# Attention's maximum pass: the causal mask moves from TensorE matmuls to a fused VectorE instruction

### What does this kernel compute?

```python
scores = jnp.einsum('bqhd,bkhd->bhqk', q, k)
scores = scores + jnp.einsum('bqr,bkr->bqk', q_rope, k_rope)[:, None]
scores = scores / scale
causal = jnp.triu(jnp.ones((Tt, Tt), dtype=bool), k=1)
scores = jnp.where(causal[None, None], -jnp.inf, scores)
w = jax.nn.softmax(scores, axis=-1)
attn = jnp.einsum('bhqk,bkhd->bqhd', w, v).reshape(Bb, Tt, D_MODEL)
```

### What does the change do?

VectorE adds the mask and takes the maximum in one instruction per query tile. `causal` holds zeros and, in its last 128 columns, the triangle; `masked` takes the instruction's full-width output, which nothing reads. The maxima are negated when the transposed block is copied. Units go by head: tiles 0 and 1 in one bank, tile 2, tile 3; a group has units -1 to 11. Unit -1 shares a slot with unit 0. The core of the diff:

```diff
-        maskq = sb("maskq", [P, P], BF16)
+        causal = sb("causal", [P, T])
+        masked = sb("masked", [P, 2, T], BF16)
...
-        N_MX = 12 * NG
+        MX_G = 3 * GH + 1
+        N_MX = MX_G * NG
...
@@ VectorE @@
                 def maximum(b, g, j, first):
...
-                        ins = nc.vector.tensor_copy(nmaxT[:], bank[0:GH * TT, 0:P])
-                    elif j == 0:
-                        ins = nc.vector.tensor_reduce(to[:, :, 0], bank[:].rearrange("p (h k) -> p h k", h=GH),
-                                                      AX_X, ALU.max, negate=True)
-                    elif j < 3:
-                        h = 2 * (j - 1)
-                        ins = nc.vector.tensor_reduce(to[:, h:h + 2, 1], bank[:].rearrange("p (h k) -> p h k", h=2),
-                                                      AX_X, ALU.max, negate=True)
-                    elif j < 7:
-                        ins = nc.vector.tensor_reduce(to[:, j - 3, 2:3], bank[:, 0:3 * P], AX_X, ALU.max, negate=True)
-                    else:
-                        ins = nc.vector.tensor_reduce(to[:, j - 7, 3:4], bank[:], AX_X, ALU.max, negate=True)
-                    ins.then_inc(mx_free, 1)
+                        nc.vector.tensor_scalar(nmaxT[:], bank[0:GH * TT, 0:P], -1.0, None, ALU.mult).then_inc(mx_free, 1)
+                        return
+                    hq, part = j // 3, j % 3
+                    at = 0
+                    if not (first and g == 0 and j < 2):
+                        dve.wait_ge(mx_free, use - 1)
+                    dve.nop(nofuse=True)
+                    for i in ((0, 1), (2,), (3,))[part]:
+                        n = P * (i + 1)
+                        last = nc.vector.tensor_tensor_reduce(masked[:, (g + j) % 2, at:at + n], bank[:, at:at + n], causal[:, T - n:T], 1.0, MASKED,
+                                                              ALU.add, ALU.max, nmax[:, g % 2, hq, i:i + 1])
+                        at += n
+                    last.then_inc(mx_free, 1)
...
-                        for unit in range(3 * hq - 1, 3 * hq + 2):
+                        for unit in range(3 * hq - (hq == 0), 3 * hq + 3):
...
@@ TensorE @@
                 def maximum(b, g, j, first):
...
-                        n = P * (i + 1)
-                        for k, hq in enumerate(heads):
-                            slot = GH * g + hq
-                            nc.tensor.matmul(out[:, k * n:(k + 1) * n], qs[0:KC, slot, i * P:(i + 1) * P],
-                                             ks_hi[0:KC, slot, 0:n], start=True, stop=False)
-                            last = nc.tensor.matmul(out[:, (k + 1) * n - P:(k + 1) * n], identb[:], maskq[:],
-                                                    start=False, stop=True)
+                        slot = GH * g + j // 3
+                        at = 0
+                        for i in ((0, 1), (2,), (3,))[j % 3]:
+                            n = P * (i + 1)
+                            last = nc.tensor.matmul(out[:, at:at + n], qs[0:KC, slot, i * P:(i + 1) * P],
+                                                    ks_hi[0:KC, slot, 0:n], start=True, stop=True)
+                            at += n
                     last.then_inc(mx_ready, 1)
```

More of the change, by code:

```diff
@@ L922, in load_max @@
                 def load_max(b, g):
-                    sp.wait_ge(mx_free, N_MX * b + 12 * (g + 1))
+                    sp.wait_ge(mx_free, N_MX * b + MX_G * (g + 1))
                     sp.nop(nofuse=True)
@@ L976, in _ @@
                 nc.gpsimd.memset(power[:], -0.5).then_inc(var_eps, 1)
-                nc.gpsimd.memset(maskq[:], 0.0).then_inc(zeroed, 1)
+                nc.gpsimd.memset(causal[:], 0.0).then_inc(zeroed, 1)
                 pool.wait_ge(zeroed, 1)
-                nc.gpsimd.affine_select(out=maskq[:], in_=maskq[:], compare_op=ALU.is_ge, fill=MASKED,
+                nc.gpsimd.affine_select(out=causal[:, T - P:T], in_=causal[:, T - P:T], compare_op=ALU.is_ge, fill=MASKED,
                                         base=0, pattern=[[-1, P]], channel_multiplier=1).then_inc(zeroed, 1)
@@ L1100, in maximum @@
                 def maximum(b, g, j, first):
-                    use = N_MX * b + 12 * g + j
-                    bank = MX[j % 2]
+                    use = N_MX * b + MX_G * g + j
+                    bank = MX[(g + j) % 2]
                     dve.wait_ge(mx_ready, use + 1)
-                    to = nmax[:, g % 2]
                     if j == -1:
@@ L1184, in body @@
                         mb, mg = (b, g + 2) if g < 2 else (b + 1, g - 2)
-                        for unit in range(3 * hq - 1, 3 * hq + 2):
+                        for unit in range(3 * hq - (hq == 0), 3 * hq + 3):
                             if g < 2 or rest or s == 2 * GH and unit == -1:
                                 maximum(mb, mg, unit, False)
-                            if todo:
+                            if todo and unit >= 0:
                                 todo.pop(0)()
@@ L1195, in body @@
                                     second_part(b + 1, u, False)
+                dve.wait_ge(zeroed, 2)
                 nc.vector.memset(ones_row[:], 1.0)
@@ L1215, in _ @@
                 for g in range(2):
-                    for j in range(-1, 11):
+                    for j in range(-1, 3 * GH):
                         if g or j >= 0:
@@ L1306, in _ @@
                 pe.wait_ge(w_loaded, 16 * N_W_LOADS)
-                pe.wait_ge(zeroed, 2)
-                ident, identb = const["ident"], const["identb"]
+                ident = const["ident"]
                 def project(b, u, first):
@@ L1344, in maximum @@
                 def maximum(b, g, j, first):
-                    use = N_MX * b + 12 * g + j
-                    out = MX[j % 2]
+                    use = N_MX * b + MX_G * g + j
+                    out = MX[(g + j) % 2]
                     if not (first and g == 0 and j < 2):
@@ L1416, in body @@
                             pe.wait_ge(score_loaded[g], 16 * N_SCORE * (b + 1))
+                        mb, mg = (b, g + 2) if g < 2 else (b + 1, g - 2)
                         for j in range(3):
                             score(b, s, j, first)
[L1420 to L1425, removed]
+                            for unit in ((-1,) if s % GH == 0 and j == 0 else ()) + (3 * hq + j,):
+                                if g < 2 or rest or s == 2 * GH and unit == -1:
+                                    if unit == 0:
+                                        stacked(mb, mg)
+                                    maximum(mb, mg, unit, False)
                         if hq == 0 and not (first and g == 0):
@@ L1466, in build @@
         ident = ctx.enter_context(nc.sbuf_tensor("ident", [P, P], F32))
-        identb = ctx.enter_context(nc.sbuf_tensor("identb", [P, P], BF16))
         made = ctx.enter_context(nc.semaphore("ident_made"))
@@ L1471, in _ @@
             def _(pool):
-                nc.gpsimd.memset(ident[:], 0.0)
-                nc.gpsimd.memset(identb[:], 0.0).then_inc(made, 1)
+                nc.gpsimd.memset(ident[:], 0.0).then_inc(made, 1)
                 pool.wait_ge(made, 1)
[L1475 to L1478, removed]
+                nc.gpsimd.affine_select(out=ident[:], in_=ident[:], compare_op=ALU.not_equal, fill=1.0,
+                                        base=0, pattern=[[-1, P]], channel_multiplier=1)
+        const = {"ident": ident}
         ffn, attention = ffn_weights(nc, ctx), attention_weights(nc, ctx)
```

### What does the profiler show before the change?

How to read it: one execution, slowest core, us unless ns; L and a number is a source line. 1 busy time by engine, 2 the same in 40 slices (tenths; PEclk the granted TensorE clock), 3 DMA queues, 4 the chain that set the end, 5 groups by cost and what they waited for, 6 DMA issues and landing times. The chain is left out here.

```text
span 1662.4 us, 35494 instructions
## 1 busy us (share of the span) xinstructions
PE 1380.9 (83%) x9216; PEld 811.4 (49%) x9217; DVE 1112.2 (67%) x3148; ACT 798.8 (48%) x1731; POOL 715.2 (43%) x1155
## 2 busy tenths in 40 slices
PE   6885983488989999998989999989999995886795
PEld 4664661144545445444454444544544552664573
DVE  6995882466675766667657676676665662888685
ACT  5883661044444444344444444443444452776463
POOL 3774772143433333334343343333433322476475
PEclk9997996599999999999999999999999997998898
DMA  5444650534535336354363353543634522343563
GB/s 190 146 144 138 187 174 29 133 106 105 138 100 144 103 87 158 98 124 120 92 166 96 95 149 108 124 120 83 152 91 111 142 53 78 109 145 116 156 191 104
DMA packets 150806, 203.94 MB, mean 123 GB/s; under 512 B 19898, under 2 KB 125906, under 8 KB 150610
## 3 DMA queue, kind: packets, MB, share of 16 engines
q1 hardware_dynamic: 121170, 117.91, 24.6%
q0 software_dynamic: 28416, 84.19, 19.3%
q10 hardware_dynamic: 1152, 1.07, 0.2%
HBM read 82.71 MB, written 72.13 MB: 93 GB/s over the span
## 5 line engine op out<-in xcount | busy, mean ns | idle before, releaser
L1276 ACT ACTIVATE at_probs<-bank 128x512 f32<-128x512 f32 (+1 forms) x768 | 379.0, 524 | 339.4 <-PE bank L1382 330.8
L1012 POOL TENSOR_SCALAR_AFFINE_SELECT at_probs<-at_probs 128x256 f32<-128x256 f32 x512 | 202.0, 419 | 515.0 <-ACT at_probs L1276 511.1
L1366 PE MATMUL bank<-at_ks_hi,at_qs 96*128 96x128 f16 (+3 forms) x1024 | 283.8, 310 | 76.9 <-DVE at_nmax L1118 40.1
L1380 PE MATMUL bank<-at_qs,at_ks_hi 97*128 97x512 f16 (+3 forms) x1024 | 308.8, 302 | 5.1 <-ACT at_probs L1276 4.0
L1382 PE MATMUL bank<-at_qs,at_ks_lo 96*128 96x512 f16 (+3 forms) x1024 | 282.0, 301 | 0.0
L1368 PE MATMUL bank<-at_maskq,identb 128*128 128x128 bf16 x1024 | 204.7, 225 | 0.0
L1115 DVE TENSOR_REDUCE at_nmax<-bank 128x2 f32<-128x512 f32 x128 | 87.9, 687 | 170.0 <-PE bank L1368 170.0
L1120 DVE TENSOR_REDUCE at_nmax<-bank 128x1 f32<-128x512 f32 x256 | 169.3, 685 | 41.1 <-PE bank L1368 38.9
L1366 PEld LDWEIGHTS bank<-at_ks_hi,at_qs 96*128 96x128 f16 x1024 | 100.8, 99 | 177.0 <-DVE at_nmax L1118 85.9
L697 PE MATMUL bank<-ffn_we,f_sxT 128*128 x576 | 161.7, 405 | 8.9 <-issue 7.2
L300 POOL DMA_INDIRECT routed<-f_rows,f_row_i x128 | 126.6, 989 | 70.3 <-DVE f_row_i L523 37.9
(11 more groups left out here) (142 smaller groups left out, 2283.6 us busy)
## 6 DMA issues: line engine op xcount, KB each, us to landing
f_srow<-routed SPq DMA_DIRECT2D x144, 130.0 KB, 2.2
at_qs<-at_rot_q POOLq DMA_DIRECT2D x64, 256.0 KB, 3.9
at_ks_hi<-at_rot_k_hi POOLq DMA_DIRECT2D x64, 256.0 KB, 5.0
at_ks_lo<-at_rot_k_lo POOLq DMA_DIRECT2D x64, 256.0 KB, 5.7
f_x<-in_x SPq DMA_DIRECT2D x16, 512.0 KB, 4.0
at_x<-x SPq DMA_DIRECT2D x16, 512.0 KB, 5.2
scratch_q<-at_q SPq DMA_DIRECT2D x16, 512.0 KB, 2.8
scratch_k_hi<-at_k_hi SPq DMA_DIRECT2D x32, 256.0 KB, 2.4
```

The source lines that it names most:

```text
L1012: nc.gpsimd.affine_select(out=tiles, in_=tiles, compare_op=ALU.is_ge, fill=0.0, base=0, pattern=[[0, 2], [1, P]], channel_multiplier=-1).t ...
L1276: nc.scalar.activation(probs[:, g % 2, hq, at:at + n], SC[j][:, 0:n], ACT.Exp, scale=SCALE).then_inc(probs_ready, 1)
L1366: nc.tensor.matmul(out[:, k * n:(k + 1) * n], qs[0:KC, slot, i * P:(i + 1) * P], ks_hi[0:KC, slot, 0:n], start=True, stop=False)
L1380: nc.tensor.matmul(SC[j][:, at:at + n], ks_hi[:, slot, keys], qs[:, slot, kt * P:T], start=True, stop=False)
```

### How fast was the old version?

| | before |
|---|---|
| median of 3 runs | 1661.71 us (1660.71 to 1662.13) |
| span of the profiled execution | 1662.4 us |
| TensorE matmul busy | 1380.9 us, 83% |
| VectorE busy | 1112.2 us, 67% |
| ScalarE busy | 798.8 us, 48% |
| L1366 matmuls (scores for the maximum), 1024 | 283.8 us busy, 76.9 us idle before them, 40.1 of it until the maximum of L1118 |
| L1368 matmuls (mask), 1024 | 204.7 us busy, 0.0 us idle before them |
| L1120, L1118, L1115 maxima | 169.3, 133.7, 87.9 us busy |

### What was predicted before the run?

The prediction took VectorE to limit the maximum pass in plain heads, TensorE about five heads of 16 and head 0 of each group. 30 us saved on mask matmuls against 60 us for the column: net 30 us slower, 1692 us, range 1630 to 1745.

### Did it help?

New time over old: 1.0603, so slower.

The changed kernel takes 1763.18 us (1758.35 to 1764.56) against 1661.92 us: 1.0603 times as long, 95% interval 1.0583 to 1.0624, or 101 us slower.

A forecast was written before the change was run, and what follows sets the result against it.

The forecast's parts named there:

- The step that failed: the column of maxima as an extra small instruction on a full VectorE, 60 us: Heads 1 to 3 of each group: the fused instruction's second result costs 0.085 to 0.157 us each, 60 us more taken.
- the error that the same prediction avoided for the mask matmuls: Mask matmuls on TensorE show 220 ns, but the next starts 0.06 us later, so each was priced at 0.06 us.
- its premise: Plain heads (no projections): VectorE limits the maximum pass; seven maxima run back to back for 4.3 us in heads 2 and 3.
- The rate: Fused maximum on VectorE runs at the plain one's rate: 685 ns over 512 columns, 536 over 384.
- The 30 us that the mask matmuls were to give back: Where TensorE limits, about 80 heads plus 48: removing the mask matmuls saves 0.24 us in each, 30 us less.
- Three units per head were taken as free: Heads 1 to 3: maxima go from 5.57 to 5.52 us, head 0's third unit running under the weighing matmuls; no cost added.

### Why was the prediction wrong?

Forecast were 1692 us in a range of 1630 to 1745; measured were 1763.18, against 1661.92 before. The direction was right by luck: the forecast slowdown rested on an extra instruction that cost almost nothing, and the measured one came from something that the prediction put at nothing.

**The main cause was not in the prediction.** It added up the work of TensorE and VectorE and gave no price to a longer loop. 70 us of the 101 come from where VectorE's loop over the sequences lies in the instruction stream. With 65 one-element memsets ahead of the attention phase, and nothing changed in the loop, the changed kernel took 1693.54 us instead of 1763.18. Unshifted, VectorE fetches five blocks of 8192 bytes in each turn and stands still behind its branch, about 2.9 us from the branch to the first instruction behind it; shifted, it fetches none. The stall costs more than it lasts: TensorE waits 2.00 us, its granted clock falls (0.66 over the next 5 us), the weighing behind it takes 3.78 us instead of 2.36, and head 0 takes 12.27 us instead of 8.19. Head 0 takes 8.28 us with the loop shifted, which over 12 turns is 48 us of the 70; most of the rest is in heads 3 and 6, where the clock fell in 26 stretches and with the loop shifted in 18. With VectorE's loop written out the kernel took 1682.53 us and head 0 took 8.16. The number of instructions alone is not the cause: the kernel before, padded from 181 to the same 320 with 139 one-element memsets, took 1659.14 us and fetched none. That a loop in four blocks loses its first and one in three does not fits all traces; the blocks that VectorE can hold were not measured by themselves.

The Trainium skill (Runtime: NRT & Kernel Launch, "Instruction fetch mechanics") says that a taken branch whose target is outside the blocks at hand must fetch it before going on, and suggests unrolling. The stall of 2.9 us and the run with the loop written out agree. The same section of the Trainium skill gives blocks of 16 KiB, two at a time. VectorE's here were 8192 bytes, and a loop of 320 instructions in three of them ran without fetches: here the measurement decides.

**The step that failed: the column of maxima as an extra small instruction on a full VectorE, 60 us.** It is an extra instruction, 82 ns long, just under the 0.085 to 0.157 us assumed. The Trainium skill (VectorE: DVE Perf Modes, "Two Vector instructions with no wait between them") says that an op with an accumulator output is two instructions. The trace has 1024 such reads and agrees. But the successor of a fused maximum starts with the read: 0.610 us after a fused maximum of 512 columns began, 0.608 us after a plain one (0.451 and 0.443 us for 384 columns; lower quartiles). So the column cost about 0.01 us each time instead of 0.085 or more, and heads 9 to 15, most of which the prediction took to be limited by VectorE, took 19.54 us for 19.48. The length of an instruction was charged as if it were a distance between starts, the error that the same prediction avoided for the mask matmuls.

The same error stood in its premise. It read seven plain maxima in 4.3 us as a VectorE without a pause; but the four of 512 columns among them began 0.61 to 0.72 us apart, and 0.61 us is enough where work is waiting.

**The rate was right.** A fused maximum takes 685 ns over 512 columns and 541 over 384; 685 and 536 were read for the plain one.

**The 30 us that the mask matmuls were to give back did not come: the clock took them.** With VectorE's loop written out, and matmuls of zeros put back where the mask matmuls had been, the kernel took 1692.00 us for 1682.53 without them, but a sequence of the loop lasted the same, 68.66 us with them and 68.70 without. Without them the heads other than 3 and 6 were 1.3 us per sequence shorter, some 17 us over 13 sequences. Heads 3 and 6 were 1.3 us longer, because the clock fell there in 14 stretches and with the matmuls in 3. TensorE idled 105.3 us before the maximum's matmuls without them, 83.3 with them.

**Three units per head were taken as free and cost 11 us.** With the new units and the old operations the kernel took 1675.32 us against 1664.05; heads 4 and 6 to 8 grew.

These terms leave 101 - 70 - 11 = 20 us. They belong to the fused instruction together with the smaller load on TensorE (the kernel with the loop shifted took 1693.54 us, the one with the new units and the old operations 1675.32), and partly to the 65 memsets themselves, at most 65 x 59 ns = 4 us. Read by heads, the first of these two is longer above all in head 3, 7.28 us against 6.38: there its clock fell in 6 stretches, and in the other kernel in none. How the 20 us divide was not tested. That 1692 us lies next to 1693.54, the time with the loop shifted, is chance: its terms were others.

### What carries over to other kernels?

A change that adds instructions to an engine's loop can cost fetches at every turn, whatever the instructions do; these runs show it for VectorE, where a shift by 65 instructions took 70 us away. Look at the DMA queues of one turn for instruction fetches and at the first instruction behind the branch for idle time that "issue" ends; then shift the loop by some tens of instructions, or write it out, before judging the change. And price an instruction by the distance to its successor's start, not by its length.

### What had not been expected of the hardware

- Where a loop lies decides: 320 instructions in VectorE's loop cost five fetches and about 2.9 us a turn in one place and none 65 instructions later, 70 us in 12 turns.
- A pause of TensorE is paid again behind it: after the stall the clock fell in head 0. In head 3, some 20 us later, it fell in 11 stretches, against 6 with the loop shifted and 3 with it written out; how the stall reaches that far was not traced.
- The accumulator read of the fused maximum is 82 ns long and delayed its successor by about 0.01 us.
- 139 extra memsets of 59 ns in VectorE's idle time did not slow the kernel before: 0.9972 (0.9959 to 0.9985).
